# Router-weight scaling of the tile results on VectorE, and the shared second bias folded into the experts'

### What does this kernel compute?

```python
x = x + _L0_gnn_ref(_layernorm(x), adj, weight, bias)    # 64 graphs x 128 nodes x 128 features
x = x + _L0_ffn_ref(_layernorm(x), ...)

def _L0_ffn_ref(x, Wr, W1s, b1s, W2s, b2s, W1p, b1p, W2p, b2p):   # D 128, F 512, E 8, K 2
    shared = gelu(x @ W1s + b1s) @ W2s + b2s
    rw = softmax(x @ Wr)
    topw, topi = top_k(rw, K)
    topw = topw / sum(topw)                     # the two weights of a token sum to one
    mask = sum(one_hot(topi, E) * topw)
    h = gelu(einsum('bsd,edf->bsef', x, W1p) + b1p)
    priv = einsum('bsef,efd->bsed', h, W2p) + b2p
    return shared + einsum('bsed,bse->bsd', priv, mask)
```

### Which lines change?

The scaling of y_b to y moves from ACT (one step later than y_b, after the first half of the gelu) to DVE (in the step of y_b, after both low halves). The product that put the shared second bias into PSUM is gone, with its constant matrix, its scaling and its two fp16 halves; the first product of a group now starts the bank. The shared bias is loaded to all partitions and added once, in the step after the sixteen that each begin a group, to the eight second biases of the experts, which the tiles add; the copies of second weights and biases to the tiles wait for that.

```diff
@@ -131,7 +130,7 @@
         wg, wg_centered = sb("wg", [128, D]), sb("wg_centered", [128, D])
         w16 = sb("w16", [128, (EXPERTS + 1) * WSPAN - 2 * D], F16)
         wr16 = sb("wr16", [128, 2, EXPERTS], F16)
-        b2_f, b2_16 = sb("b2_f", [64, D]), sb("b2_16", [64, D], F16)
+        b2_shared = sb("b2_shared", [128, D])
         w_in = sb("w_in", [128, 2, 2, F])
         b_in = sb("b_in", [128, 2, F])
         w_shift = sb("w_shift", [128, F])
...
@@ -284,11 +282,9 @@
                     sp.dma_start(bias_f[p:p + 1, :], gb.rearrange("(a n) -> a n", a=1)).then_inc(s_const_in, 16)
 
             def load_b2():
-                for p in (0, 32):
-                    sp.dma_start(b2_f[p:p + 1, :], b2s.rearrange("(a d) -> a d", a=1)).then_inc(s_b2_in, 16)
-
+                sp.dma_start(b2_shared[:, :], b2s.rearrange("(a d) -> a d", a=1).to_broadcast([128, D])).then_inc(s_b2_in, 16)
                 sp.dma_start(b2_private, b2p.rearrange("(a e) d -> a e d", a=1).to_broadcast([128, EXPERTS, D])).then_inc(
-                    s_b2_private_in, 16)
+                    s_b2_in, 16)
 
             def load_weights(n):
 
...
@@ -358,7 +354,7 @@
                 wait_apart(sp, (t_y_b, t.number - 3))
                 sp.dma_start(w2_words[:, t.slot4, :], w_words[:, bass.ds(at + F, F + D)]).then_inc(s_w2_in[t.slot4], 16)
 
-            sp.wait_ge(s_b2_private_in, 16)
+            sp.wait_ge(s_b2_sum, 1)
             for n in range(2):
                 load_w2(Tile(0, n), slice(n, n + 1))
             for n in range(3):
...
@@ -534,10 +528,6 @@
             def high_router():
                 act.wait_ge(s_wr_shift, 1)
                 act.activation(wr16[:, 0, :], banks[:, 2, 0:EXPERTS], ACT.Copy).then_inc(s_wr_hi, 1)
-
-            def high_b2():
-                act.wait_ge(s_b2_scaled, 1)
-                act.activation(b2_16[:, :], b2_f[:, :], ACT.Copy).then_inc(s_b2_hi, 1)
 
             def w2_high(n):
                 at = SPLIT_ORDER[n] * WSPAN + 2 * F
...
@@ -640,8 +630,6 @@
                 if i - 1 in WEIGHT_STEPS[1:]:
                     w2_high(WEIGHT_STEPS.index(i - 1))
                 x_high(g[1])
-                if i == 3:
-                    high_b2()
 
             act.wait_ge(s_gap_zero, 1)
             act.activation(half_tanh[:, :], gap[:, :], ACT.Gelu)
...
@@ -661,15 +649,6 @@
 
                 if t0:
                     unit(0)
-                if t2:
-
-                    wait(t_y_b, t2.done)
-                    wait(s_y_out[t2.slot], t2.half * 32)
-                    wait(t_meta, t2.done)
-                    for a in range(2):
-                        last = act.activation(y[:, t2.slot, a, :], y_b[:, t2.slot, a, :], ACT.Copy,
-                                              scale=meta[:, t2.slot4, a, 0:1])
-                    last.then_inc(t_y, 1)
                 if t0:
                     unit(1)
 
...
@@ -732,19 +711,14 @@
             def down(g, u):
                 if not g:
                     return
+                if u == 0 and first(g):
+                    pe.wait_ge(s_w_in[0], 48)
                 if u == 0:
-                    if first(g):
-                        pe.wait_ge(s_w_in[0], 48)
-                        pe.wait_ge(s_b2_lo, 1)
                     wait(s_y, g.number)
-
-                    pe.matmul(bank_y(0), out_gain[:, :],
-                              b2_16[:, :].rearrange("p (a d) -> p a d", a=1).to_broadcast([64, J, D]), start=True, stop=False,
-                              skip_group_check=True)
                 wait(s_gelu, g.number * C + u + 1)
                 for j in range(J):
                     mm = pe.matmul(bank_y(0)[:, j * D:(j + 1) * D], h_s[:, g.slot, u, j * NODES:(j + 1) * NODES],
-                                   w2_s[:, u, :], start=False, stop=u == C - 1, skip_group_check=True)
+                                   w2_s[:, u, :], start=u == 0 and j == 0, stop=u == C - 1, skip_group_check=True)
                 if u == C - 1:
                     mm.then_inc(s_down, 1)
 
...
@@ -944,15 +918,6 @@
                 dve.wait_ge(s_wr_hi, 1)
                 dve.tensor_tensor(wr16[:, 1, :], banks[:, 2, 0:EXPERTS], wr16[:, 0, :], ALU.subtract).then_inc(s_wr_lo, 1)
 
-            def scale_b2():
-                dve.wait_ge(s_b2_in, 32)
-                dve.tensor_scalar(b2_f[:, :], b2_f[:, :], BS, None, ALU.mult).then_inc(s_b2_scaled, 1)
-
-            def low_b2():
-
-                dve.wait_ge(s_b2_hi, 1)
-                dve.tensor_tensor(b2_16[32:33, :], b2_f[32:33, :], b2_16[32:33, :], ALU.subtract).then_inc(s_b2_lo, 1)
-
             def sum_weights(n):
                 dve.wait_ge(s_shift, n + 1)
                 wait(s_w1lo, n)
...
@@ -972,6 +937,13 @@
                 dve.wait_ge(s_w1hi, n + 1)
                 dve.tensor_tensor(w16[:, at + F:at + 2 * F], w_shift[:, :], w16[:, at:at + F],
                                   ALU.subtract).then_inc(s_w1lo, 1)
+
+            def add_shared_b2():
+
+                dve.wait_ge(s_b2_in, 32)
+                dve.tensor_tensor(b2_private, b2_private,
+                                  b2_shared[:, :].rearrange("p (a d) -> p a d", a=1).to_broadcast([128, EXPERTS, D]),
+                                  ALU.add).then_inc(s_b2_sum, 1)
 
             def make_table():
 
...
@@ -1321,10 +1293,8 @@
                 if i - 1 in WEIGHT_STEPS:
                     w1_low(WEIGHT_STEPS.index(i - 1))
                 x_low(g[1])
-                if i == 2:
-                    scale_b2()
-                if i == 4:
-                    low_b2()
+                if i == GROUPS:
+                    add_shared_b2()
 
             stats_of_x(Group(0))
             moments_of_x(Group(0))
...
@@ -1357,6 +1327,15 @@
                                              op0=ALU.mult, op1=ALU.add).then_inc(t_y_b, 1)
                 if t0:
                     low(1)
+                if t1:
+
+                    wait(t_y_b, t1.done)
+                    wait(s_y_out[t1.slot], t1.half * 32)
+                    wait(t_meta, t1.done)
+                    for a in range(2):
+                        last = dve.tensor_scalar(y[:, t1.slot, a, :], y_b[:, t1.slot, a, :], meta[:, t1.slot4, a, 0:1], None,
+                                                 ALU.mult)
+                    last.then_inc(t_y, 1)
 
             tile_steps(dve, tile_step)
 
```

More of the change, by code:

```diff
@@ L121, in build @@
         bias_gain = sb("bias_gain", [64, 128], F16)
-        out_gain = sb("out_gain", [64, 128], F16)
         bias_rows = sb("bias_rows", [64, D], F16)
@@ L203, in bank_y @@
             return banks[:, 6 + slot, :]
-        s_const_in, s_b2_in, s_b2_private_in = sem("const_loaded"), sem("b2_loaded"), sem("private_b2_loaded")
+        s_const_in, s_b2_in, s_b2_sum = sem("const_loaded"), sem("b2_loaded"), sem("b2_summed")
         s_w_in = [sem(f"w_loaded{n}") for n in range(2)]
@@ L220, in build @@
         (s_zero, s_rows_zero, s_cpool, s_pad, s_shift, s_w1sum, s_w1hi, s_w1lo, s_w2hi, s_w2lo, s_wr_shift,
-         s_wr_hi, s_wr_lo, s_gb_scaled, s_gb_hi, s_gb_lo, s_b2_scaled, s_b2_hi, s_b2_lo) = (sem(n) for n in (
+         s_wr_hi, s_wr_lo, s_gb_scaled, s_gb_hi, s_gb_lo) = (sem(n) for n in (
              "zeroed", "bias_rows_zeroed", "pool_constants", "padding_ready", "w1_shift", "w1_sum", "w1_high", "w1_low", "w2_high",
-             "w2_low", "wr_shift_s", "wr_high", "wr_low", "gb_scaled", "gb_high", "gb_low",
-             "b2_scaled", "b2_high", "b2_low"))
+             "w2_low", "wr_shift_s", "wr_high", "wr_low", "gb_scaled", "gb_high", "gb_low"))
         (s_adj_turned, s_adjT, s_z, s_zT, s_g, s_x2, s_stats1, s_mom1, s_stats2, s_mom2, s_xs, s_hi, s_lo,
@@ L427, in _ @@
             wait = waiter(pool)
-            pool.memset(bias_f[:, :], 0.0)
-            pool.memset(b2_f[:, :], 0.0).then_inc(s_rows_zero, 1)
+            pool.memset(bias_f[:, :], 0.0).then_inc(s_rows_zero, 1)
             pool.memset(gap[:, :], 0.0).then_inc(s_gap_zero, 1)
@@ L436, in _ @@
             pool.memset(bias_gain[:, :], 1.0 / BS)
-            pool.memset(out_gain[:, :], 1.0 / BS)
             pool.memset(half_power[:, :, :], -0.5)
```

### What did one profiled run look like?

The page is one execution under the profiler, slowest core; times in us unless marked ns, Lnnn a source line. Parts: engine busy times, 40 slices in busy tenths (PEclk is TensorE's granted clock), DMA queues, the critical chain, the costliest instruction groups (busy, mean ns, idle before and its releaser), DMA issues.

```text
span 476.4 us, 15245 instructions
## 1 busy us (share of the span) xinstructions
PE 400.5 (84%) x4319; PEld 335.1 (70%) x4320; DVE 325.9 (68%) x1223; ACT 325.0 (68%) x672; POOL 316.3 (66%) x393
## 2 busy tenths in 40 slices
PE   3768999999999999969989999999999998891000
PEld 3555777778777768758878888888888887790000
DVE  3689988889889777146666777777767676571432
ACT  2446767767676755249889999999999998891000
POOL 7257677677776777607666777776777667684664
PEclk9978999999999999989999999999999999996555
DMA  7839252552524712535555555555665555632998
GB/s 209 232 92 291 75 140 77 157 138 72 140 74 115 200 51 77 172 111 183 171 188 187 176 193 199 190 199 191 198 199 190 192 181 182 200 125 91 332 374 295
DMA packets 65041, 81.71 MB, mean 172 GB/s; under 512 B 8453, under 2 KB 43657, under 8 KB 65001
## 3 DMA queue, kind: packets, MB, share of 16 engines
q1 hardware_dynamic: 47912, 59.18, 40.4%
q0 software_dynamic: 8640, 17.84, 11.1%
q10 hardware_dynamic: 8448, 4.20, 3.0%
HBM read 33.90 MB, written 24.02 MB: 122 GB/s over the span
## 4 chain that ended last, share of the span: by engine, by line
PE 30%; POOL 24%; issue 20%; DMA 8%; SPq 4%; DVE 3%; ACT 1%; POOLq 1%; ACTq 0%; DVEq 0%
POOL routed_parts L504 15%; PE banks L746 8%; PE banks L728 6%; POOL routed_rows L485 5%; DMA w<-routed_parts 4%; PE banks L901 3%; DMA rows<-routed_rows 3%; PE banks L782 3%; POOL meta L512 2%; PE banks L766 2%; PE banks L916 2%; POOL w L519 1%; SPq L349 1%; PE banks L707 1%; DVE x L1365 1%
## 5 line engine op out<-in xcount | busy, mean ns | idle before, releaser
L504 POOL DMA_INDIRECT routed_parts<-y,meta x142 | 139.6, 983 | 71.6 <-issue 51.3
L485 POOL DMA_INDIRECT routed_rows<-row,slots x128 | 126.0, 984 | 57.4 <-issue 34.8
L1343 DVE SCALAR_TENSOR_TENSOR h<-h 128x512 f16<-128x512 f32 x142 | 99.1, 698 | 50.0 <-ACT h L660 47.3
L901 PE MATMUL banks<-xT,w 128*128 128x256 f16 x852 | 117.9, 276 | 2.9 <-ACT h L657 0.9
L916 PE MATMUL banks<-w_t,h 128*128 128x128 f16 x1704 | 107.2, 219 | 1.2 <-DVE h L1343 1.1
L916 PEld LDWEIGHTS banks<-w_t,h 128*128 128x128 f16 x1704 | 101.0, 98 | 3.5 <-DVE h L1343 1.5
L657 ACT ACTIVATE h<-banks 128x512 f32<-128x512 f32 x142 | 83.0, 585 | 21.0 <-PE banks L901 16.9
L660 ACT ACTIVATE h<-h 128x512 f16<-128x512 f32 x142 | 89.5, 630 | 5.0
L901 PEld LDWEIGHTS banks<-xT,w 128*128 x852 | 74.7, 98 | 18.5 <-issue 7.3
L746 PEld LDWEIGHTS banks<-w_s,h_s 128*128 128x128 f32 x512 | 64.1, 191 | 11.3 <-issue 6.5
L746 PE MATMUL banks<-w_s,h_s 128*128 128x128 f32 x512 | 67.4, 278 | 0.0
(11 more groups left out here) (119 smaller groups left out, 470.9 us busy)
## 6 DMA issues: line engine op xcount, KB each, us to landing
w_t<-w SPq DMA_DIRECT2D x71, 320.0 KB
rows<-routed_rows SPq DMA_DIRECT2D x71, 130.0 KB
w<-routed_parts SPq DMA_DIRECT2D x32, 256.0 KB, 4.6
adj_t<-in_adj SPq DMA_DIRECT2D x16, 256.0 KB, 3.1
out<-x ACTq DMA_DIRECT2D x16, 256.0 KB, 4.7
routed_parts<-y,meta POOLq DMA_INDIRECT x142
b_in<-in_L_ffn_b1p SPq DMA_DIRECT2D x8, 256.0 KB
w_in<-in_L_ffn_W1p SPq DMA_DIRECT2D x8, 256.0 KB
```

Source lines behind the costliest of these rows:

```text
L485: pool.indirect_dma_start(routed, bass.IndirectOffsetOnAxis(ap=slots[:, g.slot3, r, j:j + 1], axis=0), row[:, g.slot3, j, r, :], None).the ...
L504: pool.indirect_dma_start(parts, bass.IndirectOffsetOnAxis(ap=meta32[:, t2.slot4, a, 1:2], axis=0), y[:, t2.slot, a, :], None).then_inc(s_ ...
L901: mm = pe.matmul(banks[:, 4 + u, v * TILE:(v + 1) * TILE], w16_at(at, 0, a, 2 * u + v), xT[:, t0.slot, b, 0:TILE], start=m == 0, stop=m == 2)
L1343: dve.scalar_tensor_tensor(out=h16[:, t0.slot, 1, u, :], in0=h[:, u, :], scalar=HS, in1=h16[:, t0.slot, 0, u, :], op0=ALU.mult, op1=ALU.su ...
```

### What were the times without the change?

| | |
|---|---|
| time, median of 3 | 477.69 us (477.04 to 478.1) |
| the profiled execution's own time | 478.13 us |
| its span | 476.4 us |
| granted TensorE clock, mean | 0.939 |
| PE busy | 400.5 us (84%) |
| PE weight loads | 335.1 us (70%) |
| DVE busy | 325.9 us (68%) |
| ACT busy | 325.0 us (68%) |
| POOL busy | 316.3 us (66%) |

### What did the forecast say?

GpSimd's scatters were taken to limit the group stage's gain, and three engines at 2.85 to 2.95 us per tile the tile stage. 477.7 - 3 - 4 = 470.7 us, between 462 and 480 us.

### What happened to the run time?

Change in run time: -1.7%.

The changed kernel takes 469.56 us (median of 4, 468.72 to 470.53) against 477.37 us of the kernel before on the same chip (4 runs): ratio 0.983, 95% interval 0.98 to 0.9859. Its profiled span is 467.0 us, where the span before was 476.4 us.

A forecast was written before the change was run, and what follows sets the result against it.

The forecast's parts named there:

- The group stage, 3 us: Dropping the 387 ns bias product from each of 16 groups gives back 0.2 us per group, about 3 us in all.
- The one addition on DVE: Bias addition near the group stage's end, estimated at 1 to 2 us on DVE, should cost nothing or half a microsecond.
- The tile stage, 4 us: Moving the scalings from ACT to DVE makes a tile 3.00 us, 0.06 less, times 71 tiles: 4 us gained.
- The step that failed: Tile stage: ACT named the fullest elementwise engine, 47.44 of 50 us; its two scalings take 2 x 387 ns per tile.
- The busy shares of ACT and DVE: Tile stage: without the scalings ACT falls to about 73%; with them DVE rises to about 2.85 us per tile, 93%.
- GpSimd's shortest cycle of 2.87 us: Tile stage: GpSimd's shortest cycle in the trace, given with its scatters, copy and issue gaps per tile.
- The way to the slower side: Tile stage: DVE's scalings hold back low halves and xT copies, 3.2 us per tile, 485 us in all; slower 0.17.

### Why was the prediction right, and where it was wrong?

The change took the kernel from 477.4 to 469.6 us. A tile's period here is the distance from the start of its first product to that of the next tile's; 68 of 70 are counted, from the third on, in the trace of one execution.

**The main cause.** In the stage of the tiles the scaled result is ready earlier, and that brings later rows in time. GpSimd's scatters wait for the result; behind them in GpSimd's queue stands the copy that frees a row buffer, and behind that SyncE's load of later rows. From a tile's second product to its scatter it took 5.15 us before and 3.98 us after, and SyncE's wait for the copy fell from 4.5 to 1.1 us in 150 us. The sum of the 68 periods fell by 7.6 us (212.7 to 205.1 us), and 5.2 us of that are a few long periods, five before and one after; TensorE waited for rows in four of the five and in the one. That this loop carries it is shown from the other side: with DVE scaling later (5.95 us to the scatter) SyncE waited 13.5 us for the copy, 19 periods were long and the kernel took 488.7 us; with GpSimd's copy put ahead of its scatters, the result as late as ever, SyncE waited 0.9 us, one period was long and the kernel took 481.4 us. The move of the scaling alone shortened the stage of the tiles from 220.1 to 214.4 us, the bias part alone only to 219.3 us. Chance has a share in the count of long periods: three of the four waits before, and the one after, fell on row loads that took 3.3 to 3.9 us to land where the median is 2.13 us.

**It is for the most part not the work taken off ACT.** With copies as long as the old scalings (386 ns) put back at the end of ACT's step, read by nobody, ACT was busy 47.81 of 50 us, more than the 47.44 us before, and the tile periods up to 3.6 us stayed at 2.99 us against 3.00 us in the changed kernel and 3.04 us before. The kernel took 472.0 us, a ratio to the kernel before of 0.9866 (0.9827 to 0.9904), where the changed kernel has 0.983 (0.98 to 0.9859): 1.7 us more by the ratios, with intervals that overlap. The same copies between the two gelus delay the scatter to 4.75 us and brought TensorE's waits for rows back (9.1 us idle ahead of the transposes against 8.6 us before and 5.2 us after); that kernel took 473.9 us, 0.9898 (0.9861 to 0.9935).

**The group stage, 3 us.** Right in size. The bias product was taken to give back 0.2 us of its 387 ns per group, limited by GpSimd's scatters. In the trace the way from the last product ahead of it to the second product went from 1.06 to 0.65 us on TensorE, 0.41 us per group, so it was worth more to TensorE; but the last scatter came only 2.5 us earlier, 0.18 us per group, and the bias part alone gave 2.2 us. That GpSimd's scatters keep the rest, as was forecast, fits this, but no run isolates it. The one addition on DVE took 1.22 us at 173.4 us, and the scatter beside it 1.44 us where its neighbours took 0.96 us, in a row of scatters that stand back to back: about the half microsecond that the forecast allowed.

**The tile stage, 4 us.** Right in direction, short in size: 6.8 us in the profiled stage. The term was "3.00 us per tile, 0.06 less", from 3.06 us. Tiles without a long wait did come to 3.00 us. But they had been at 3.04 us, so that the even part is 2.4 us, and the long waits for rows, which the prediction did not see, made the rest. Against that, 0.9 us went to the first two tiles, where TensorE was granted 1.2 GHz for 6.8 us instead of 3.4 us. That the total came within 1.2 us of the forecast 470.7 us is in part luck, as ACT's load, from which the 4 us were argued, made little of the gain.

**The step that failed** is the reading of ACT as the limit because it was the fullest elementwise engine. TensorE was fuller, 49.26 of 50 us, and the tile went on at its pace or waited for rows. ACT's busy share told that its queue was dense, not that a tile waited for its throughput. What counted was when its result came: the scaling stood a step late, behind a gelu and its high half. It also stood ahead of the second gelu (321.15 to 321.73 us in the trace) and delayed the second low half, but TensorE's product did not wait for that half: the seventh of its 24 matmuls, the first to need it, started 0.16 us after it. The even 0.035 us per tile lie at the border of two tiles, where TensorE's load of a weight offset into a register took 357 ns before and 309 ns after and its weight loads idled 152 and 106 ns; why that load got shorter is open.

**The busy shares of ACT and DVE.** ACT was to fall to 73% and fell to 79% (39.39 of 50 us). DVE was to rise to 93% and rose to 83% (41.34 of 50 us): a scaling took 293 ns in the mean, not 343. Neighbouring instructions overlap (in the trace before, the gelu at 321.73 us starts ahead of the scalings' end at 321.83 us), so that the share moves less than the sum of their lengths.

**GpSimd's shortest cycle of 2.87 us** was neither the shortest nor a floor: in the trace before, the scatters of two tiles stand as little as 2.55 us apart (from 431.23 us), and with DVE scaling late 2.63 us (302.56 to 305.19 us). In the changed kernel TensorE is busy 49.60 of 50 us, and its first products start at 304.07, 307.00 and 309.94 us.

**The way to the slower side**, DVE holding back what stands behind the scalings for 485 us, is what a different place does: scaling between the low halves gave 488.7 us. The change avoids it by scaling after both. Part of the loss, 7 us, went through another engine: a late result made late scatters, late copies and late row loads, and came back with GpSimd's copy ahead of its scatters (481.4 us).

**What stays open.** Which part of the gain is ACT's load: full copies at its end cost 3.1 us of the stage, in four long periods, and 1.7 us of time with an interval that overlaps that of the changed kernel; that of the full copies between the gelus lies just clear of it (0.9861 against 0.9859). With ACT scaling at the early place the result is as early as on DVE (3.75 us to the scatter), rows are in time (idle 5.1 us), and still the kernel took 479.3 us: its even periods are 3.19 us long, because TensorE stands at the border of two tiles, 384 ns where its register load takes over 0.4 us and 117 ns where it does not, with all else ready at least 0.77 us ahead. Why the register load is long is open. It is so where SyncE's own load starts less than 0.8 us ahead, but in another kernel it was not; with SyncE reading its registers ahead of its waits TensorE's load was short again, SyncE's long (553 ns instead of 272 ns), and the kernel took 482.8 us. The scaling alone gave 2.9 us of time with an interval of 1.2 to 4.5 us, the bias part 2.2 us, and the two together 7.8 us; whether they help each other is not settled.

### What carries over to other kernels?

In a software pipeline over engines with in-order queues, an engine's busy share does not tell what its work costs: ask when its result comes and what stands behind it in the next queue, a release of a buffer and the load that waits for it above all. To learn whether an engine's load matters, put the load back without its dependences, at two places. And look at the few long periods apart from the even ones: here they held 5.2 of the 7.6 us that the tiles' periods gained.

### What was not expected of the hardware?

GpSimd's scatter lengthens beside DVE. Before, all 98 scatters of 250 to 400 us took about the same, 968 ns in the mean; after, 39 of them took over 1.1 us, 1.31 us in the mean, and the mean of all is 1,097 ns. Lines of the timeline after:

```profile
309.24 0.69 DVE L1313 SCALAR_TENSOR_TENSOR h<-h 128x512 f16<-128x512 f32 x1 [0.29 <-ACT h L648]
...
309.48 1.31 POOL L498 DMA_INDIRECT routed_parts<-y,meta  x1 [0.16 <-issue]
...
310.08 0.42 DVE L1323 SCALAR_TENSOR_TENSOR y_b<-banks,w_t 128x256 f32<-128x256 f32 x1 [0.15 <-PE banks L890]
```

In the mean a long scatter shares 0.78 us with the low halves, which have two inputs in SBUF, and 0.41 us with the making of y_b; a short one of the same kernel shares 0.23 and 0.05 us, and 0.39 us with the new scalings without getting longer. The Trainium skill, SBUF — State Buffer, section "SBUF: two separate sides", has GpSimd and DVE share a port pair that one instruction holds whole, taken by DVE operations with two SBUF inputs among others, these only against a GpSimd operation that reads SBUF. The overlap agrees, but no run here isolates it, and short scatters of the kernel before share 0.57 us with the low halves too. The one addition of biases, with two inputs in SBUF, has it in the group stage of the kernel after; other scatters around it take 0.96 us:

```profile
173.40 1.22 DVE L944 TENSOR_TENSOR w<-w,b_shared 128x1024 f32<-128x1024 f32 x1
174.01 1.44 POOL L479 DMA_INDIRECT routed_rows<-row,slots  x1 [0.31 <-issue]
```

A register load takes about 0.30 us on TensorE's queue and, in the kernel with ACT scaling early, 0.54 to 0.59 us in the mean where SyncE's load of a row number starts less than 0.8 us ahead of it (45 of 56 tiles). From its end to the tile's first weight load it is 0.61 to 0.63 us in the mean of each kernel, so that a longer load comes out as a longer gap.

ACT took 293 ns for a 128x128 copy scaled by a constant and 386 ns with a scale per partition; DVE took 293 ns for the latter in the mean.
